# A decoder layer with sampled cross attention: the second pass of its interpolation weights on GpSimd instead of ScalarE

## The chip, the cores and the metric

One core of one Trainium2 chip. The time is that of the program on the device in microseconds (us), the median of the runs of one kernel; lower is better. TensorE does matmuls, VectorE, ScalarE and GpSimd elementwise work. Each engine takes its own instructions in order, and the engines wait for one another by semaphores. In the rows PE is TensorE, DVE is VectorE, ACT is ScalarE, POOL is GpSimd.

## What is computed

A decoder layer over 8 batches of 256 tokens of 256 features, each with a context of up to 120 rows. A delta-rule attention with multi-scale depthwise convolutions, a gate, an output projection and a layer-norm come first; then a deformable cross attention; then a mixture of 8 experts and a last layer-norm. The change touches the cross attention, in short:

```python
k, v = ctx @ Wk + bk, ctx @ Wv + bv              # 120 rows, 16 heads of 16
loc = wrap(offset(q) + ref + position)           # one position for each token, head and k = 0..4
x = loc * S2 / (S2 - 1) - 0.5
# linear interpolation of the rows m = 0..119 of k and v at x
g = sum over m of max(0, 1 - |x - m|) * (k, v)[m]
score_k = (q . g_k) / 4;  out = softmax over k of score_k, times g_v
```

## The kernel before

Everything is written by hand: one program for each engine, semaphores, and a table that sets the order. Stage A of a batch is its attention, T its 98 convolution taps, B its cross attention with the sampling, R the rest of the cross attention and the routing, F the projections and short convolutions of a later batch. They run skewed: A of batch i+1, B of batch i, R of batch i-1 and F of batch i+2 are interleaved segment by segment. `SEGMENTS` names the segments, `BESIDE` gives each one of B, R, F and T a place among A's segments, and every engine's generator yields at these names, so the table fixes each engine's order. Batches 2 to 5 run in a hardware loop, the others unrolled; the experts follow when all batches are through.

Sampling in stage B. TensorE spreads the positions of eight heads over 120 partitions and subtracts the row number: `distances(k, half, part)`, two heads to a PSUM bank, four banks for each `half`, on two banks in turn. ScalarE reads each bank with an absolute value into `nhat[half]` (120 partitions x 2048 elements). When all four are read, `weights(k, half)` turns the tile in place into max(0, 1 - |x - m|):

```python
act.activation(nhat[half][:, :, :], nhat[half][:, :, :], ACT.Relu, scale=-1.0,
               bias=1.0).then_inc(sem["nhat"], 1)
```

Then TensorE multiplies it by the key/value table `tab` (`gathers`), ScalarE reads the product out into `gT`, TensorE transposes it (`turn_gathered`) and ScalarE reads it into `gs`. GpSimd multiplies keys by queries (`products(i, k)`, tile `prod`), and VectorE sums that up into scores (`score`, line L1548). With five k and two halves there are ten `weights` for each batch.

VectorE carries the taps (L1252, `acc`), each a multiply-add with two inputs in SBUF. It also evicts the steps of a blocked matrix inverse in stage A (tiles `Tb` and `Ta`, L1278). GpSimd carries squares, masks, `rrms` and `rstd` (a power -0.5, L1686) and the four scatters of a batch to the experts.

Of the kernel before, what the change touches and what calls it, by code (L numbers as in the profile page):

```python
# [193 lines left out]
def decoder_layer(nc, x_tok, xT, ctxT, mask, wqkv, wb, convw, msw, kmix, cmix, fw1, fw1s, fb1, fw2,  # L194
# [11 lines left out]
    with ctx:  # L206
# [20 lines left out]
        Bk = bank_ring(ctx, nc, "B", B_USES, psum[4:6])  # L227
# [736 lines left out]
        def _(act):  # L964
# [87 lines left out]
            def stage_b(i):  # L1052
                yield "x1T"
                read_out(Bk, i, "x1T", x1T[:, :, :], halves)
                yield "Qc"
                bank = wait_filled(Bk, act, i, "Qc")
                for m in range(2):
                    last = nc.scalar.activation(QT[:, m, :], bank[:, m * T:(m + 1) * T],
                                                ACT.Identity, bias=bq_sb[:, m:m + 1])
                last.then_inc(was_read(Bk, "Qc"), 1)  # L1060
                yield "Qt"

                at_least(act, sem["prod"], total("prod", i, 0))
                read_out(Bk, i, "Qt", Qs[:, :, :], halves, scale=0.5 * XD ** -0.5)

                def distances(k, half, part):
                    for j in (2 * part, 2 * part + 1):
                        read_out(Bk, i, f"dist{k}{half}_{j}", nhat[half][:, 2 * j:2 * j + 2, :],
                                 lambda b: b[0:S2, :].rearrange("p (m t) -> p m t", m=2), ACT.Abs)

                def weights(k, half):

                    wait_read(Bk, act, i, f"dist{k}{half}_2", f"dist{k}{half}_3")
                    act.activation(nhat[half][:, :, :], nhat[half][:, :, :], ACT.Relu, scale=-1.0,  # L1074
                                   bias=1.0).then_inc(sem["nhat"], 1)

                yield "first0"

                at_least(act, G["filled"], i * G["uses"])
                distances(0, 0, 0)  # L1080
                distances(0, 0, 1)
                weights(0, 0)
                yield "first1"
                distances(0, 1, 0)
                distances(0, 1, 1)
                weights(0, 1)
                for k in range(NK - 1):
                    for half in range(2):
                        yield f"gather{k}{half}"
                        read_out(G, i, f"chan{k}_{half}", gT[half][:, :, :], halves)  # L1090
                        yield f"dist{k}{half}"
                        distances(k + 1, half, 0)
                        yield f"hats{k}{half}"
                        if half:
                            if k == 0:

                                at_least(act, sem["actx"], total("actx", i, 0))
                            if k > 1:
                                act.wait_ge(sem["prod"], total("prod", i, k - 1))
                            read_out(G, i, f"gather{k}_0", samples(0, k), keys_values)  # L1100
                        distances(k + 1, half, 1)
                        if half:
                            read_out(G, i, f"gather{k}_1", samples(1, k), keys_values)
                        weights(k + 1, half)

            def stage_r(i):
                for half in range(2):
# [70 lines left out]
        def _(dve):  # L1178
# [205 lines left out]
            def stage_b(i):  # L1384
# [33 lines left out]
                for n, use in enumerate(("Kt", "Vt")):  # L1418
                    bank = wait_filled(Bk, dve, i, use)
                    dve.scalar_tensor_tensor(tab[:, :, n, :],  # L1420
                                             bank[0:S2, 0:D].rearrange("p (h d) -> p h d", h=XH),
                                             (1.0, 0.5)[n],
                                             xb_sb[0:S2, n, :].rearrange("p (h d) -> p h d", h=XH),
                                             ALU.mult, ALU.add)\
                        .then_inc(was_read(Bk, use), 1)
                for k in range(NK - 2):
                    yield f"gather{k + 1}0"
# [250 lines left out]
        def _(pool):  # L1678
# [65 lines left out]
            def products(i, k):  # L1744

                for c in range(NC):
# [3 lines left out]
                pool.tensor_tensor(prod[k % 2][:, :, :, :], gs[:, :, k % 2, :, :],  # L1750
                                   split(Qs[:, :, :], XH), ALU.mult).then_inc(sem["prod"], 1)

            def stage_b(i):
                for k in range(NK - 1):
                    if k == 3:

                        yield "gather30"
                        pool.wait_ge(sem["x1"], total("x1", i, 2))
                        if not (isinstance(i, int) and i == 0):
                            wait_read(R, pool, i - 1, "xout")  # L1760
                        pool.tensor_tensor(res[:, :, :], x1[:, :, :],
                                           xb_sb[:, 2, :].unsqueeze(1).broadcast_to([P, NC, D]),
                                           ALU.add).then_inc(sem["res"], 1)
                    yield f"hats{k}1"
                    if k == 0:
                        wait_read(Bk, pool, i, "Qt")
                        at_least(pool, sem["scr_last"], total("scr_last", i, 0))
                    products(i, k)
# [148 lines left out]
```

## Time and profile before

| what | us |
|---|---|
| median of 3 runs | 1642.81 (1638.8 to 1644.34) |
| the profiled execution, its own time | 1635.19 |
| its span from first to last instruction | 1633.4 |
| busy in the span: TensorE matmul | 1269.8 |
| VectorE | 1057.3 |
| ScalarE | 739.6 |
| GpSimd | 390.1 |

The span runs from the first to the last instruction. An engine's busy time is the sum of its instructions; matmuls are pipelined, so a busy TensorE is not one at its peak. A releaser is what ended an engine's idle time, inferred from semaphores.

### The profile page before, as it was taken

The numbers are of one execution on the slowest core, as the hardware profiler recorded it, in microseconds if no ns is written. First come the engines' busy times: TensorE is split into PE (matmuls) and PEld (weight loads), VectorE is DVE, ScalarE is ACT, GpSimd is POOL, SyncE is SP. The second block draws the span as 40 slices with busy tenths as digits, with TensorE's granted clock in tenths as the row PEclk, the third lists the DMA queues.
The fourth block names the chain that finished last, engine by engine and source line by source line (L and its number), as shares of the span: only waits on it lengthen the run. The fifth ranks groups of instructions, "written<-read, shape, count | busy, mean of one in ns | idle before, by whom it ended". The sixth has DMA issues, their size and how long they took to land. (4 is left out here: it accounts for less than half of the span.)

```text
span 1633.4 us, 24753 instructions
## 1 busy us (share of the span) xinstructions
PE 1269.8 (78%) x8512; PEld 1053.7 (65%) x8512; DVE 1057.3 (65%) x2387; ACT 739.6 (45%) x1185; POOL 390.1 (24%) x301
## 2 busy tenths in 40 slices
PE   5875888688778768876886787687767279999992
PEld 4764776576657557755765675576544269999992
DVE  4965965885678378748855884785242456676764
ACT  1321764465355636554654555365349032333320
POOL 3202203311411241133113212411112203332223
PEclk7895997798789788878997798889667589999996
DMA  7100000000000000000000000000020014445314
GB/s 297 42 1 21 7 1 20 8 21 1 28 7 15 1 28 10 10 20 8 20 0 23 11 14 0 22 7 14 28 85 13 14 50 101 102 128 141 94 20 122
DMA packets 37798, 63.59 MB, mean 39 GB/s; under 512 B 8573, under 2 KB 27494, under 8 KB 34762
## 3 DMA queue, kind: packets, MB, share of 16 engines
q1 hardware_dynamic: 28250, 44.75, 8.3%
q0 software_dynamic: 9456, 17.71, 4.8%
q8 instruction: 46, 0.75, 0.2%
q14 instruction: 46, 0.38, 0.1%
HBM read 39.36 MB, written 22.09 MB: 38 GB/s over the span
## 5 line engine op out<-in xcount | busy, mean ns | idle before, releaser
L1252 DVE SCALAR_TENSOR_TENSOR acc<-vpad,msw,acc 128x256 f32<-128x256 f32 x736 | 327.4, 512 | 5.1
L967 ACT ACTIVATE nhat<-bank 120x512 f32<-120x512 f32 x320 | 174.1, 600 | 83.8 <-PE bank L556 83.1
L556 PE MATMUL bank<-ixp,sel 97*120 97x256 bf16 x640 | 132.4, 333 | 62.2 <-ACT nhat L967 48.5
L1074 ACT ACTIVATE nhat<-nhat 120x2048 f32<-120x2048 f32 x80 | 153.3, 1916 | 4.4
L556 PEld LDWEIGHTS bank<-ixp,sel 97*120 97x120 bf16 x640 | 86.8, 162 | 96.4 <-ACT nhat L967 71.0
L1750 POOL TENSOR_TENSOR prod<-gs,Qs 128x512 f32<-128x512 f32 x40 | 51.8, 1295 | 388.9 <-ACT gs L967 251.4
L967 ACT ACTIVATE W<-bank 128x512 f32<-128x512 f32 x168 | 95.8, 598 | 102.5 <-PE bank L556 56.4
L556 PE MATMUL bank<-w_part,hT_part 128*128 128x256 f32 x1152 | 140.1, 283 | 0.0
L556 PEld LDWEIGHTS bank<-w_part,hT_part 128*128 128x128 f32 x1152 | 138.7, 192 | 0.0
L556 PE MATMUL bank<-xeT_part,w_part 128*128 128x512 f32 (+1 forms) x768 | 135.8, 338 | 1.5 <-DVE xeT_part L1562 1.5
L1800 POOL DMA_INDIRECT y_rows<-ye,yrow_i x48 | 77.3, 1610 | 223.2 <-DVE ye L1612 215.5
L556 PEld LDWEIGHTS bank<-xeT_part,w_part 128*128 128x128 f32 x768 | 118.5, 190 | 18.3 <-issue 1.9
L556 PE MATMUL bank<-Tb,W 128*128 128x128 f32 x384 | 67.0, 347 | 44.6 <-DVE Tb L1278 44.6
L556 PE MATMUL bank<-nhat,tab 120*32 120x256 f32 x1280 | 100.2, 438 | 1.8 <-ACT nhat L1074 1.8
L559 PE MATMUL bank<-masks,W 128*128 128x128 f32 x288 | 51.2, 320 | 63.7 <-DVE W L1353 33.0
L967 ACT ACTIVATE h<-bank,b 128x512 f32<-128x512 f32 (+1 forms) x128 | 72.0, 581 | 54.4 <-PE bank L556 45.0
L556 PEld LDWEIGHTS bank<-Tb,W 128*128 128x128 f32 x384 | 62.3, 254 | 49.0 <-issue 48.8
L559 PEld LDWEIGHTS bank<-masks,W 128*128 128x128 f32 x288 | 38.0, 163 | 73.6 <-DVE W L1353 35.7
L1548 DVE TENSOR_REDUCE sc<-prod 128x32 f32<-128x512 f32 x40 | 27.3, 682 | 87.3 <-POOL prod L1750 87.2
L559 PE MATMUL bank<-masks,gT 128*128 128x128 f32 x320 | 62.2, 337 | 21.0 <-ACT gT L967 21.0
L967 ACT ACTIVATE gT<-bank 128x512 f32<-128x512 f32 x80 | 47.3, 593 | 66.9 <-PE bank L556 66.9
L559 PEld LDWEIGHTS bank<-masks,gT 128*128 128x128 f32 x320 | 49.6, 178 | 30.3 <-issue 26.7
(253 smaller groups left out, 2501.6 us busy)
## 6 DMA issues: line engine op xcount, KB each, us to landing
w<-in_w SPq DMA_DIRECT2D x16, 1024.0 KB, 9.0
expert_in<-gs POOLq DMA_DIRECT2D x6, 1056.0 KB, 12.4
xe<-expert_in SPq DMA_DIRECT2D x8, 792.0 KB, 6.1
xT<-in_xT SPq DMA_DIRECT2D x8, 256.0 KB, 2.9
xT_fusion<-in_xT SPq DMA_DIRECT2D x8, 256.0 KB, 2.5
x_tok<-in_x_tok SPq DMA_DIRECT2D x8, 256.0 KB, 2.6
y_rows<-x SPq DMA_DIRECT2D x8, 256.0 KB, 2.5
fx<-y_rows SPq DMA_DIRECT2D x8, 256.0 KB, 4.0
```

The costliest lines, as they stand in the source:

```text
L556: return nc.tensor.matmul(o, lhsT, rhs, start=first, stop=last)
L559: return nc.tensor.transpose(o, a, eye if ident is None else ident)
L967: nc.scalar.activation(dst, view(bank), func, **kw).then_inc(was_read(ring, use), 1)
L1074: act.activation(nhat[half][:, :, :], nhat[half][:, :, :], ACT.Relu, scale=-1.0, bias=1.0).then_inc(sem["nhat"], 1)
L1252: ins = dve.scalar_tensor_tensor(dst, src, w, dst, ALU.mult, ALU.add)
L1548: count_in(dve.tensor_reduce(sc[:, :, k, :], prod[k % 2][:, :, :, :], AX.X, ALU.add), name)
L1750: pool.tensor_tensor(prod[k % 2][:, :, :, :], gs[:, :, k % 2, :, :], split(Qs[:, :, :], XH), ALU.mult).then_inc(sem["prod"], 1)
L1800: pool.indirect_dma_start(out=y_dram, out_offset=bass.IndirectOffsetOnAxis(ap=yrow_i[j][:, t:t + 1], axis=0), in_=ye[j][:, t, :], in_offse ...
```

## The change

The ten `weights` of a batch leave ScalarE. GpSimd makes them as min(|x - m|, 1) - 1, which is the old value with its sign turned, and VectorE makes the key/value tables with the sign turned too, so the products are the same. On GpSimd the instructions stand at the segments `first0`, `first1` and `hats00` to `hats31`.

```diff
-                def weights(k, half):
-
-                    wait_read(Bk, act, i, f"dist{k}{half}_2", f"dist{k}{half}_3")
-                    act.activation(nhat[half][:, :, :], nhat[half][:, :, :], ACT.Relu, scale=-1.0,
-                                   bias=1.0).then_inc(sem["nhat"], 1)
-
...
-                weights(0, 0)
...
-                weights(0, 1)
...
-                        weights(k + 1, half)
...
-                                             (1.0, 0.5)[n],
+                                             (-1.0, -0.5)[n],
...
-                                             ALU.mult, ALU.add)\
+                                             ALU.mult, ALU.subtract)\
...
+            def weights(i, k, half):
+
+                wait_read(Bk, pool, i, f"dist{k}{half}_2", f"dist{k}{half}_3")
+                pool.nop(nofuse=True)
+                pool.tensor_scalar(nhat[half][:, :, :], nhat[half][:, :, :], 1.0, 1.0, ALU.min,
+                                   ALU.subtract).then_inc(sem["nhat"], 1)
+
             def stage_b(i):
+                for half in range(2):
+                    yield f"first{half}"
+                    weights(i, 0, half)
...
+                    yield f"hats{k}0"
+                    weights(i, k + 1, 0)
                     yield f"hats{k}1"
+                    weights(i, k + 1, 1)
```

The first place is GpSimd's queue at the end of a period, in the unrolled one before the loop (`o3`, `o2` belong to the gate of stage A; line numbers differ by the edit). Before:

```order
L1761 TENSOR_TENSOR x1_bo<-x1,xb 128x512
L1730 TENSOR_TENSOR o3<-vt,wts 128x512
L1735 TENSOR_TENSOR o2<-W2_1 128x512
L1686 TENSOR_TENSOR rrms<-rms,minus_half 128x8
L1750 TENSOR_TENSOR prod1<-gs,Qs 128x512
L1686 TENSOR_TENSOR rstd<-ve,minus_half 128x2
```

And now:

```order
L1762 TENSOR_TENSOR x1_bo<-x1,xb 128x512
L1721 TENSOR_TENSOR o3<-vt,wts 128x512
L1726 TENSOR_TENSOR o2<-W2_1 128x512
L1748 TENSOR_SCALAR nhat0<-nhat0 120x2048
L1677 TENSOR_TENSOR rrms<-rms,minus_half 128x8
L1748 TENSOR_SCALAR nhat1<-nhat1 120x2048
L1741 TENSOR_TENSOR prod1<-gs,Qs 128x512
L1677 TENSOR_TENSOR rstd<-ve,minus_half 128x2
```

`weights(4,0)` stands ahead of `rrms`, and `weights(4,1)` ahead of the product of k = 3. The second place is GpSimd's queue in the first half of a period. Before:

```order
L1750 TENSOR_TENSOR prod0<-gs,Qs 128x512
L1775 TENSOR_TENSOR gs<-gs,sce 128x1280
L1686 TENSOR_TENSOR rstd2<-ve2,minus_half 128x2
L1750 TENSOR_TENSOR prod0<-gs,Qs 128x512
L1788 DMA expert_in<-x2,sslot_i 6144x264 x4
L1750 TENSOR_TENSOR prod1<-gs,Qs 128x512
```

And now:

```order
L1741 TENSOR_TENSOR prod0<-gs,Qs 128x512
L1779 TENSOR_TENSOR gs<-gs,sce 128x1280
L1748 TENSOR_SCALAR nhat0<-nhat0 120x2048
L1748 TENSOR_SCALAR nhat1<-nhat1 120x2048
L1677 TENSOR_TENSOR rstd2<-ve2,minus_half 128x2
L1748 TENSOR_SCALAR nhat0<-nhat0 120x2048
L1748 TENSOR_SCALAR nhat1<-nhat1 120x2048
L1741 TENSOR_TENSOR prod0<-gs,Qs 128x512
L1792 DMA expert_in<-x2,sslot_i 6144x264 x4
L1748 TENSOR_SCALAR nhat0<-nhat0 120x2048
L1748 TENSOR_SCALAR nhat1<-nhat1 120x2048
L1741 TENSOR_TENSOR prod1<-gs,Qs 128x512
```

Six passes are in this stretch; the product of k = 0 is behind the first four of them, and the scatters (DMA) are ahead of the last two. The third place is ScalarE's queue at the kernel mix of stage A (its read-out is `W0_0`). Before:

```order
L967 ACTIVATE W0_0<-bank2 128x512
L967 ACTIVATE nhat0<-bank4 120x512
L967 ACTIVATE nhat0<-bank5 120x512
L1074 ACTIVATE nhat0<-nhat0 120x2048
L967 ACTIVATE gT1<-bank7 128x512
L967 ACTIVATE nhat1<-bank4 120x512
L967 ACTIVATE nhat1<-bank5 120x512
```

And now:

```order
L967 ACTIVATE W0_0<-bank2 128x512
L967 ACTIVATE nhat0<-bank4 120x512
L967 ACTIVATE nhat0<-bank5 120x512
L967 ACTIVATE gT1<-bank7 128x512
L967 ACTIVATE nhat1<-bank4 120x512
L967 ACTIVATE nhat1<-bank5 120x512
```

The read-out of `gT1` moves up by one pass. VectorE's, TensorE's and SyncE's orders stay as they were.

## Rows read from the trace of the kernel before

**Rows 1.** Chain that ended last: its first piece (start us, us, what).

```profile
1179.15 0.75 DVE x L1381 x2
```

**Rows 2.** By stretch: length, busy PE, PEld, DVE, ACT, POOL; granted clock, DMA share, GB/s.

```profile
577.90:730.60 152.70, 118.43 (x813) 95.27 (x812) 104.97 (x252) 79.55 (x129) 37.15 (x28) 0.86 0.04 12
```

**Rows 3.** Waits, 577.9 to 730.6 us: total us, times, longest us.

```profile
PE bank L556 <- DVE Tb L1278: 6.4, 3, 2.8
...
DVE sc L1548 <- POOL prod L1750: 8.4, 2, 5.7
```

**Rows 4.** VectorE in time: start us, us, instruction; last its group on the page.

```profile
616.02 3.24 DVE L1252 SCALAR_TENSOR_TENSOR acc<-vpad,msw,acc 128x256 f32<-128x256 f32 x8
...
636.25 2.07 DVE L1252 SCALAR_TENSOR_TENSOR acc<-vpad,msw,acc 128x256 f32<-128x256 f32 x5
...
643.47 2.22 DVE L1252 SCALAR_TENSOR_TENSOR acc<-vpad,msw,acc 128x256 f32<-128x256 f32 x4
...
654.21 7.20 DVE L1252 SCALAR_TENSOR_TENSOR acc<-vpad,msw,acc 128x256 f32<-128x256 f32 x18
...
L1252 DVE SCALAR_TENSOR_TENSOR acc<-vpad,msw,acc 128x256 f32<-128x256 f32 x736 | 327.4, 512 | 5.1
```

**Rows 5.** ScalarE in order of time, same columns.

```profile
617.42 1.91 ACT L1074 ACTIVATE nhat<-nhat 120x2048 f32<-120x2048 f32 x1
...
635.29 1.91 ACT L1074 ACTIVATE nhat<-nhat 120x2048 f32<-120x2048 f32 x1
...
642.60 1.92 ACT L1074 ACTIVATE nhat<-nhat 120x2048 f32<-120x2048 f32 x1
...
685.59 1.91 ACT L1074 ACTIVATE nhat<-nhat 120x2048 f32<-120x2048 f32 x1
...
695.40 1.92 ACT L1074 ACTIVATE nhat<-nhat 120x2048 f32<-120x2048 f32 x1
...
697.67 0.36 ACT L967 ACTIVATE gst<-bank 12x256 f32<-12x256 f32 x1
...
720.57 1.08 ACT L967 ACTIVATE nhat<-bank 120x512 f32<-120x512 f32 x2 [0.20 <-PE bank L556]
```

**Rows 6.** TensorE in order of time, idle time before and releaser in brackets.

```profile
655.00 1.07 PE L556 MATMUL bank<-nhat,tab 120*32 120x256 f32 x16
...
688.13 1.09 PE L559 MATMUL bank<-masks,gT 128*128 128x128 f32 x4 [2.15 <-ACT gT L967]
...
694.13 1.92 PE L556 MATMUL bank<-xT,wqkv 128*128 128x256 f32 x8
```

**Rows 7.** Groups by line on GpSimd: busy us, mean ns | idle before.

```profile
L1707 POOL TENSOR_TENSOR vb<-vt,beta 128x512 f32<-128x512 f32 x8 | 8.4, 1046 | 0.0
...
L1710 POOL TENSOR_TENSOR kb<-kn,beta 128x256 f32<-128x256 f32 x8 | 5.0, 623 | 0.0
...
L1699 POOL TENSOR_SCALAR sums<-sums 128x16 f32<-128x16 f32 x8 | 2.1, 263 | 24.4 <-DVE sums L1262 18.6 <-issue 5.8
...
L1815 POOL MEMSET gs<- 128x2112 f32 x1 | 1.9, 1857 | 0.1
```

**Rows 8.** VectorE and GpSimd in order of time near 592 us.

```profile
591.48 2.69 POOL L1717 TENSOR_TENSOR Tb<-W,masks 128x512 f32<-128x512 f32 x2 [8.66 <-DVE W L1278]
...
591.91 3.72 DVE L1252 SCALAR_TENSOR_TENSOR acc<-vpad,msw,acc 128x256 f32<-128x256 f32 x5
```

**Rows 9.** GpSimd in order of time, 640 to 725 us.

```profile
642.95 1.28 POOL L1750 TENSOR_TENSOR prod<-gs,Qs 128x512 f32<-128x512 f32 x1 [12.39 <-ACT gs L967]
...
713.50 1.04 POOL L1735 TENSOR_TENSOR o<-W 128x512 f32<-128x512 f32 x1 [2.08 <-DVE W L1344]
...
715.62 1.67 POOL L1686 TENSOR_TENSOR rrms<-rms,minus_half 128x8 f32<-128x8 f32 x1 [1.07 <-DVE rms L1349]
...
722.36 1.27 POOL L1750 TENSOR_TENSOR prod<-gs,Qs 128x512 f32<-128x512 f32 x1 [5.08 <-ACT gs L967]
```

**Rows 10.** Chain that ended last, by line.

```profile
by line: PE bank L556 18.6%; PE bank L559 1.3%; ACT nhat L1074 0.9%; ACT nhat L967 0.8%; issue 0.7%; DMA xe<-expert_in 0.4%; SPq L467 0.3%; DVE fbn L1370 0.3%; DVE actx L1463 0.3%; DVE fo L1381 0.3%; ACT gT L967 0.2%; DMA y_rows<-ye,yrow_i 
```

## The prediction

> **What bounds the kernel now.** I read the table of busy time by stretch first. Seven periods run one after another, each with the attention of one batch (stage A, with the convolution taps) beside the sampling of the batch before it (stage B); the last stage A ends with its layer-norm at 1179.15 us [rows 1]. In one turn of the hardware loop, 152.7 us, TensorE is busy 118.4 us, VectorE 105.0, ScalarE 79.6, GpSimd 37.2 [rows 2]. No engine is full, so the period is a chain that hops between engines, and the waits of TensorE say where. In the first half of the period it waits for VectorE's evictions: three waits of 6.4 us in all for the `Tb` tiles alone [rows 3]. VectorE is late there not because of what it is fed but because its order puts runs of convolution taps (L1252, two SBUF inputs) ahead of those evictions: 8 taps in 3.24 us, 5 in 2.07, 4 in 2.22, 18 in 7.20 [rows 4]. So between about 616 and 662 us of this period VectorE sets the pace; in the second half it is a chain through all four.
>
> ScalarE's pass that the change takes away is 1.91 us each time [rows 5], ten a batch, 80 in all: 153 us of ScalarE's busy time. What that is worth is decided by where ScalarE's queue holds up somebody. The matmuls that read the weights do not: the `weights(1,1)` pass ends at 644.5 and its gathers start at 655.00, 10.5 us later [rows 5, 6], and the passes before and after it in the period, walked in the same way, have about as much or more. So a later pass costs TensorE nothing; a freed ScalarE helps only where some other read-out stands behind the pass.
>
> **What the pass costs on GpSimd.** The trace has no one-input GpSimd instruction of this size. Nearest rows: a MEMSET of 2112 elements is 1857 ns (0.88 ns an element, nothing read), a TENSOR_SCALAR of 16 elements is 263 ns, and the two-input products are 623 ns at 256 and 1046 ns at 512 elements, which is 1.65 ns an element and 0.2 us fixed [rows 7]. From below, 2048 elements at the MEMSET's rate are 1.80 us; from above, at the two-input slope, 0.2 + 2048 x 0.00165 = 3.6 us. The instruction reads one operand, so I take it nearer the MEMSET: 1.80 plus 0.15 us, about half of what the small TENSOR_SCALAR takes as a whole, L = 1.95 us, the same as ScalarE's 1.91. The Trainium skill (GPSIMD Engine Reference, Engine selection) says that one-input work runs there at roughly line rate; its section on side-by-side cycle accounting has 1.8 cycles an element at 1.2 GHz as a best case for a plain loop, by which 2048 elements would take an estimated 3.1 us; no run here shows which holds. For the hand-over from ScalarE I add nothing, as the old pass had such a wait too.
>
> **What it does to VectorE.** The two engines disturb each other. While GpSimd ran two `Tb` products (591.48 for 2.69 us), five taps took 3.72 us where eight elsewhere take 3.24, that is 1.7 us more than 5 x 0.40 [rows 4, 8]. A tap that meets a GpSimd instruction stands still until it ends. The Trainium skill (SBUF — State Buffer, Who interferes with whom) makes this a rule: a VectorE instruction with two SBUF inputs and a GpSimd instruction that reads SBUF exclude each other for the whole instruction, whichever came first. By that rule one input on GpSimd's side is enough, which speaks against this change; the sum below would be the same, and without the rule it is the first rival.
>
> I place each new pass where ScalarE's last read-out of its four banks ends, which is where the old one started [rows 5], or where GpSimd comes free:
> - `weights(0,0)`: behind the `gs` product of stage R; VectorE is in one-input reductions. 0.
> - `weights(0,1)`: 617.42, in the middle of the 8 taps. The taps stop for L: +1.95, and the `Tb` eviction behind them is one TensorE waits for.
> - `weights(1,0)`: 635.3 to 637.25; taps are due at 636.25 [rows 4]: +1.0, before the next `Tb` eviction.
> - `weights(1,1)`: 642.35 to 644.3; taps due at 643.47: +0.85. The product `prod` (642.95 before, 1.28 us [rows 9]) now stands behind it and stops the taps once more for 1.25 where it had cost 2.22 - 1.67 = 0.55: +0.7.
> - `weights(2,0)`: GpSimd is issuing its four scatters then; after them it falls in the 18 taps: +1.95, before the third `Tb` eviction.
> - `weights(2,1)`, (3,0), (3,1): VectorE has evictions from PSUM, nothing, and reductions. 0.
>
> That is +6.45 us where TensorE already waits for VectorE.
>
> **What it does to GpSimd's queue.** Two instructions behind the new passes are on the chain. `weights(4,0)` is placed behind the square `o` (713.50, 1.04 us) and ahead of `rrms`, which started at 715.62: 714.6 + 1.95 = 716.6, so `rrms`, on which VectorE's and TensorE's output projection hang, is +1.0 late. `weights(4,1)` is ready when ScalarE's last bank is read, 720.57 + 1.08 [rows 5], and runs to about 723.7; `prod` behind it had started at 722.36 [rows 9], +1.35, and VectorE, which already waits 8.4 us in two waits for `prod` [rows 3], has the residual sum of stage A queued behind that reduction. Together +2.35.
>
> **What a free ScalarE gives back.** At two places somebody stands behind the old pass. The pass at 685.59 holds up the read-out of `gT`, for which TensorE idles 2.15 us at 688.13 with the channel mix queued behind it [rows 5, 6]: -1.9. The pass at 695.40 holds up `pre` and then `gst` at 697.67; without it `pre` could start when its matmuls end, 694.13 + 1.92 = 696.05, instead of 697.2 [rows 5, 6]: -1.1. Elsewhere (656 us for example) what it would save lies under VectorE's taps. Together -3.0.
>
> **Sum.** A period changes by 6.45 + 2.35 - 3.0 = +5.8 us; seven make +40.6. After the eighth attention batch there are no taps, and the chain of work that ended last shows ScalarE on it: the removed line holds 0.9% of 1633.4, 14.7 us [rows 10]. There the two halves can overlap on two engines, but GpSimd's scatters stand before `weights(2,0)` and each product behind a pass; of the bounds 0 and -14.7 I take -6. Total +34.6. The profiled execution took 1635.2 us, 0.5% under the median of 1642.8; on the one base it gives 1669.8, on the other 1677.4. I forecast 1675 us.
>
> **Rivals.** (1) A one-input GpSimd instruction doesn't stop the taps. Then the 6.45 us go, a period is -0.65, and with the -6 at the end the kernel is 10.5 us faster: 1632. For it: no row has this pair. Against: everything two-input is stopped, and nothing suggests that a second read is what does it. It decides for faster as soon as the loss on taps is under 3.0 - 2.35 = 0.65 us a period plus 0.9 (the 6 us over seven), so about 1.5. Chance 0.1.
> (2) The pass costs 3.6 us. The six terms grow by 1.65 each: +9.9 a period, 15.7 x 7 = 110, nothing at the end: about 1750. An L of 2.5 would be 9.1 a period, about 1703. Chance 0.15 for L above 2.8.
> (3) Half of what the taps lose is taken up by VectorE's own idle places in that stretch (it waits for TensorE there too, and a tap has no deadline before the kernel mix at 680): 2.6 a period, +12, about 1655. Against: each of the four losses stands directly ahead of an eviction. Chance 0.2.
> (4) Forecast, L between 1.8 and 2.8: 1660 to 1712. Chance 0.55.
>
> **Numbers.** The likeliest case alone has 1660 to 1712. To hold 8 in 10 the range takes in (3) and the lower part of (2): 1642 to 1730. A difference of 0.3% (5 us) is about what a measurement can tell here. Faster by more: most of (1), 0.09. Within: the rest of it and the low end of (3), 0.08. Slower: 0.83.
>
> **What would show it.** A GpSimd line of 80 TENSOR_SCALARs with a mean near 2 us alone (stretched where it waits for a tap); L1252's mean of 512 ns [rows 4] up by the stopped time (4 x 1.6 x 7 = 45 us over 736, to about 575 ns); VectorE's busy time a period up by about 6 us; TensorE's waits for `Tb` longer; `rrms` and the last `prod` each directly behind a pass; the wait for `gT` at the channel mix gone. I am wrong if the tap's mean doesn't move (rival 1), if the pass is far over 2 us (2), or if the taps lose and the period doesn't grow (3).

## The result and the profile after

The changed kernel takes 1934.42 us (median of 4 runs, 1928.01 to 1945.98) against 1643.57 for the kernel before (4 runs, 1638.8 to 1656.46): ratio 1.1763, 95% interval 1.167 to 1.1856. The forecast of 1675 us and its range to 1730 were far too low. The profiled execution, 1945.98 us, has a span of 1943.8 us.

Groups of the page after, as in [rows 4] (line, engine, operation, count | busy us, mean ns | idle before):

```profile
L1748 POOL TENSOR_SCALAR nhat<-nhat 120x2048 f32<-120x2048 f32 x80 | 587.4, 7350 | 163.6 <-ACT nhat L967 163.4
L1243 DVE SCALAR_TENSOR_TENSOR acc<-vpad,msw,acc 128x256 f32<-128x256 f32 x736 | 428.0, 648 | 5.1
...
L1539 DVE TENSOR_REDUCE sc<-prod 128x32 f32<-128x512 f32 x40 | 27.3, 682 | 165.2 <-POOL prod L1741 165.2
...
L1204 DVE TENSOR_SCALAR y<-pre,convw 128x256 f32<-128x256 f32 x48 | 77.1, 1647 | 14.9 <-ACT pre L967 14.9
```

The first row is the answer in one number: a pass is 7.35 us and not the 1.95 that I took. The taps' mean went from 512 ns [rows 4] to 648. The reductions `sc` take 682 ns as before, but wait 165.2 us for GpSimd's products (87.2 before).

One turn of the loop, with the columns of [rows 2], and the waits in it (as [rows 3]):

```profile
883.04:1072.99 189.95, 126.60 (x813) 104.02 (x814) 142.31 (x252) 61.60 (x118) 113.15 (x38) 0.77 0.03 10
```

```profile
PE bank L556 <- DVE Tb L1269: 18.3, 3, 12.1
...
DVE sc L1539 <- POOL prod L1741: 14.9, 2, 12.1
```

The turn is 190.0 us for 152.7. The three `Tb` waits grew from 6.4 to 18.3 us, the two waits for `prod` from 8.4 to 14.9. VectorE in that turn, in order of time:

```profile
926.94 5.13 DVE L1243 SCALAR_TENSOR_TENSOR acc<-vpad,msw,acc 128x256 f32<-128x256 f32 x8
...
933.61 4.28 DVE L1243 SCALAR_TENSOR_TENSOR acc<-vpad,msw,acc 128x256 f32<-128x256 f32 x4
...
948.04 5.45 DVE L1243 SCALAR_TENSOR_TENSOR acc<-vpad,msw,acc 128x256 f32<-128x256 f32 x5
...
954.83 6.47 DVE L1491 CAST topf<-topi 128x16 f32<-128x16 uint32 x1
...
1023.05 8.18 DVE L1204 TENSOR_SCALAR y<-pre,convw 128x256 f32<-128x256 f32 x2 [0.73 <-ACT pre L967]
...
1049.36 6.25 DVE L1340 TENSOR_SCALAR rms<-rms 128x8 f32<-128x8 f32 x1
```

Not only taps stand still. A CAST of 16 elements takes 6.47 us, two TENSOR_SCALARs of 256 elements 8.18, one of 8 elements 6.25: each has one SBUF input and is stopped until a pass ends. I had looked only at the taps, and at the two places in the queue. GpSimd beside it (the answer to [rows 9]):

```profile
947.14 14.13 POOL L1748 TENSOR_SCALAR nhat<-nhat 120x2048 f32<-120x2048 f32 x2 [4.77 <-ACT nhat L967]
...
1016.94 14.15 POOL L1748 TENSOR_SCALAR nhat<-nhat 120x2048 f32<-120x2048 f32 x2 [6.61 <-ACT nhat L967]
...
1048.51 7.08 POOL L1748 TENSOR_SCALAR nhat<-nhat 120x2048 f32<-120x2048 f32 x1
1055.69 1.67 POOL L1677 TENSOR_TENSOR rrms<-rms,minus_half 128x8 f32<-128x8 f32 x1
1061.88 7.08 POOL L1748 TENSOR_SCALAR nhat<-nhat 120x2048 f32<-120x2048 f32 x1 [4.51 <-ACT nhat L967]
1068.94 1.25 POOL L1741 TENSOR_TENSOR prod<-gs,Qs 128x512 f32<-128x512 f32 x1
```

For the taps it depends on who comes first. One tap that comes into a pass, and then the run of 18 taps into which a pair of passes comes:

```profile
992.20 7.07 POOL L1748 TENSOR_SCALAR nhat<-nhat 120x2048 f32<-120x2048 f32 x1
992.23 4.73 DVE L1243 SCALAR_TENSOR_TENSOR acc<-vpad,msw,acc 128x256 f32<-128x256 f32 x1
...
978.04 7.21 DVE L1243 SCALAR_TENSOR_TENSOR acc<-vpad,msw,acc 128x256 f32<-128x256 f32 x18
980.05 19.21 POOL L1748 TENSOR_SCALAR nhat<-nhat 120x2048 f32<-120x2048 f32 x2 [0.28 <-ACT nhat L967]
```

A tap that comes into a pass is stopped, but not to its end: it is done at 996.96, 2.3 us before the pass ends (999.27), and so are 32 of the 35 taps that a pass stretched in this run; the next taps go on beside it. And 18 taps that are already running are not stopped at all (7.21 us, 7.20 before [rows 4]): there the pass waits, and the pair takes 19.21 us for 14.13.

The undisturbed pass is 7.08 us. `rrms` and the last `prod` start in the moment in which a pass ends, as forecast. The CAST (954.83 to 961.30) ends with the two passes that run from 947.14 to 961.27. The `Tb` eviction stands behind it and behind the stopped taps of 948.04, and TensorE behind the eviction:

```profile
965.18 3.75 PE L556 MATMUL bank<-Tb,W 128*128 128x128 f32 x16 [12.06 <-DVE Tb L1269]
...
1038.20 3.59 PE L556 MATMUL bank<-fw,W 128*128 128x12 f32 x16 [7.07 <-ACT W L1042]
```

The second wait comes from the stopped `y` at 1023.05: `y`, then `th` on ScalarE, then the Gelu `W`, for which TensorE waits 7.07 us.

### The profile page after: what moved, and what is told of

Read it like the earlier page. It is cut to its first block and busy times, and to the rows that moved or that the text cites. A ratio compares the mean times of both kernels' runs of the same rounds, so it can differ in the third digit from the quotient of the medians.

```text
span 1943.8 us, 24753 instructions
## 1 busy us (share of the span) xinstructions
PE 1327.9 (68%) x8512; PEld 1109.8 (57%) x8512; DVE 1318.6 (68%) x2387; ACT 597.9 (31%) x1105; POOL 984.0 (51%) x381
## 5 line engine op out<-in xcount | busy, mean ns | idle before, releaser
L1748 POOL TENSOR_SCALAR nhat<-nhat 120x2048 f32<-120x2048 f32 x80 | 587.4, 7350 | 163.6 <-ACT nhat L967 163.4
L1243 DVE SCALAR_TENSOR_TENSOR acc<-vpad,msw,acc 128x256 f32<-128x256 f32 x736 | 428.0, 648 | 5.1
L556 PE MATMUL bank<-Tb,W 128*128 128x128 f32 x384 | 76.5, 381 | 138.5 <-DVE Tb L1269 138.4
L556 PEld LDWEIGHTS bank<-Tb,W 128*128 128x128 f32 x384 | 71.6, 288 | 143.0 <-issue 143.0
L1539 DVE TENSOR_REDUCE sc<-prod 128x32 f32<-128x512 f32 x40 | 27.3, 682 | 165.2 <-POOL prod L1741 165.2
L556 PE MATMUL bank<-nhat,tab 120*32 120x256 f32 x1280 | 110.1, 474 | 33.0 <-POOL nhat L1748 33.0
L1683 POOL TENSOR_TENSOR th<-qk 128x512 f32<-128x512 f32 x16 | 18.2, 1135 | 146.7 <-DVE qk L1214 146.7
L1792 POOL DMA_INDIRECT expert_in<-x,sslot_i x32 | 39.3, 1228 | 95.4 <-DVE tok L1533 88.1
L1204 DVE TENSOR_SCALAR y<-pre,convw 128x256 f32<-128x256 f32 x48 | 77.1, 1647 | 14.9 <-ACT pre L967 14.9
```

The lines of the kernel that those rows point to most:

```text
L556: return nc.tensor.matmul(o, lhsT, rhs, start=first, stop=last)
L1204: ins = dve.tensor_scalar(y[:, t, hf, :], src, w, None, ALU.mult)
L1243: ins = dve.scalar_tensor_tensor(dst, src, w, dst, ALU.mult, ALU.add)
L1539: count_in(dve.tensor_reduce(sc[:, :, k, :], prod[k % 2][:, :, :, :], AX.X, ALU.add), name)
L1683: pool.tensor_tensor(sq[:, t, :, :], qk[:, t, :, :], qk[:, t, :, :], ALU.mult)\
L1748: pool.tensor_scalar(nhat[half][:, :, :], nhat[half][:, :, :], 1.0, 1.0, ALU.min, ALU.subtract).then_inc(sem["nhat"], 1)
```

## The experiments

Twelve kernels were run. To see where a kernel loses, I cut every period in four at rows of VectorE, and took the mean over the seven periods: **start** (from the residual norm's `x<-o,mv,rstd` to `W<-bank,nbeta`), **inverse** (to the last `Tb` eviction; the taps lie here), **mix** (to `W<-W,wts`; channel mix, fusion and gates) and **output** (to the next `x<-o,mv,rstd`; `rrms` and the last `prod` lie here). The seven periods together are read from one row of a tile's view (count: min/median/max ns, first and last start us), here before and after:

```profile
L1381 DVE TENSOR_SCALAR x<-o,mv,rstd x16: 404/410/414, 142.9 to 1179.5; 128x256 f32<-128x256 f32 x16
```

```profile
L1372 DVE TENSOR_SCALAR x<-o,mv,rstd x16: 405/410/415, 142.7 to 1455.1; 128x256 f32<-128x256 f32 x16
```

(1179.5 - 142.9) / 7 = 148.1 us and (1455.1 - 142.7) / 7 = 187.5 us. "Tail" is the span behind the last `x<-o,mv,rstd`, less the 453.9 us of before. Each ratio is against the runs of before on the same chip. The stages come from one profiled execution of each kernel, and two executions differ: dve30 and dve_tail have the same instructions in these periods, yet differ by 3.1 us a period, most of it in start and mix. The profiled execution of before (1635.2 us) is itself 7 to 10 us under its medians, that of dve30 15 us. So a difference of 1 to 2 us a period in those two stages says little by itself.

| kernel | median us | ratio (95%) | start | inverse | mix | output | period | tail |
|---|---|---|---|---|---|---|---|---|
| before | 1643 to 1646 | 1 | 15.7 | 66.8 | 48.1 | 17.5 | 148.1 | 0 |
| after | 1934.4 | 1.176 (1.167 to 1.186) | +1.5 | +15.0 | +10.2 | +12.5 | +39.4 | +34.8 |
| nopass | 1582.7 | 0.966 (0.958 to 0.974) | 0 | +0.3 | -6.0 | -0.1 | -5.7 | -13.1 |
| fast | 1649.2 | 1.004 (1.001 to 1.007) | +1.0 | +3.6 | -4.5 | +2.1 | +2.2 | -2.5 |
| one_op | 1853.1 | 1.126 (1.119 to 1.133) | +1.9 | +13.6 | +3.1 | +9.1 | +27.7 | +17.6 |
| chunks | 1812.8 | 1.105 (1.099 to 1.111) | +1.8 | +6.0 | -0.8 | +13.4 | +20.4 | +34.8 |
| ahead | 1887.4 | 1.150 (1.144 to 1.156) | +0.5 | +14.6 | +6.8 | +8.5 | +30.5 | +32.0 |
| chunks_ahead | 1727.6 | 1.050 (1.044 to 1.056) | -0.2 | +4.5 | -3.7 | +7.4 | +8.0 | +37.6 |
| shadow_ms | 1835.6 | 1.117 (1.110 to 1.125) | +1.9 | +3.0 | +5.6 | +13.5 | +24.0 | +34.0 |
| shadow_ts | 1962.9 | 1.193 (1.184 to 1.203) | +1.8 | +17.5 | +12.3 | +10.9 | +42.6 | +26.2 |
| dve30 | 1648.3 | 1.004 (1.001 to 1.007) | 0 | +0.1 | -0.2 | 0 | -0.1 | -0.7 |
| dve30_31 | 1592.1 | 0.968 (0.963 to 0.972) | +0.5 | +0.3 | -7.2 | -0.1 | -6.5 | -2.2 |
| dve_tail | 1653.5 | 1.005 (1.002 to 1.009) | +1.0 | +0.5 | +1.5 | 0 | +3.0 | -7.6 |

**price.** The pass measured by itself.

```diff
+            a3 = pa[0:S2, :].rearrange("p (h t) -> p h t", h=8)
+            probe(pool.memset(pa[:, :], 0.5))
...
+            probe(pool.tensor_scalar(a3, a3, 1.0, 1.0, ALU.min, ALU.subtract))
...
+            probe(pool.tensor_scalar(pb[0:S2, :], pa[0:S2, :], 1.0, 1.0, ALU.mult, ALU.add))
```

> The kernel before, with a row of GpSimd instructions behind its last one, alone on the chip, each waiting for the one before: TENSOR_SCALAR with min and subtract over 120 x 2048 in place and into another tile, over 1024 and 512 elements, then with one operation (min, add, mult, max), with mult and add, with subtract and mult, a copy and a product of two inputs. In the profile of the changed kernel the pass is 7.08 us at its shortest, where I had forecast 1.95 and at most 3.6. Theory A (the two operations cost it, whichever they are: 3.4 ns an element, no fixed part to speak of): min and subtract 7.1, 3.6 and 1.8 us for 2048, 1024, 512; one operation about half, 3.5 to 4; mult and add 7.1 too. Theory B (min is what is slow): min alone 5 us or more, mult and add 2 to 3.6 us. Theory C (7.08 us is contention with VectorE in the kernel): alone it takes under 4 us.

GpSimd in order of time: min and subtract in place; the same to another tile, then with 1024 and 512 elements; min, add and mult alone; mult and add; a copy; a two-input product.

```profile
1631.16 7.11 POOL L1853 TENSOR_SCALAR w<-w 120x2048 f32<-120x2048 f32 x1
1638.35 7.08 POOL L1854 TENSOR_SCALAR w<-w 120x2048 f32<-120x2048 f32 x1
1645.51 3.62 POOL L1855 TENSOR_SCALAR w<-w 120x1024 f32<-120x1024 f32 x1
1649.22 1.92 POOL L1856 TENSOR_SCALAR w<-w 120x512 f32<-120x512 f32 x1
1651.22 5.36 POOL L1857 TENSOR_SCALAR w<-w 120x2048 f32<-120x2048 f32 x1
1656.66 5.37 POOL L1858 TENSOR_SCALAR w<-w 120x2048 f32<-120x2048 f32 x1
1662.12 5.38 POOL L1859 TENSOR_SCALAR w<-w 120x2048 f32<-120x2048 f32 x1
1667.58 1.90 POOL L1860 TENSOR_SCALAR w<-w 120x2048 f32<-120x2048 f32 x1
1669.55 1.89 POOL L1861 COPY w<-w 120x2048 f32<-120x2048 f32 x1
1671.52 3.60 POOL L1862 TENSOR_TENSOR w<-w 120x2048 f32<-120x2048 f32 x1
```

The pass is 7.1 us with nobody beside it: the length is the instruction's own, not a stop. It is proportional to the elements: (7.08 - 3.62) / 1024 = 3.4 ns each. The same instruction with multiply and add is 1.90 us, a copy 1.89, and the two-input product 3.60, as my upper bound had it. So one input and one pass over the tile say nothing about the price: the operations do. None of the three theories is right as it stands. C is out, and so is A, since multiply and add is fast; of B the two numbers came (5.36 and 1.90), but its reason is not right, as add alone and mult alone are as slow as min. Max alone took 5.36 us too, subtract and mult 7.09.

**nopass.** The pass left out on both engines; the gathers take |x-m| as it stands, so the weights are not those of the reference.

```diff
-                    act.activation(nhat[half][:, :, :], nhat[half][:, :, :], ACT.Relu, scale=-1.0,
-                                   bias=1.0).then_inc(sem["nhat"], 1)
...
-                        pe.wait_ge(sem["nhat"], total("nhat", i, 2 * k + half + 1))
+                        wait_read(Bk, pe, i, f"dist{k}{half}_2", f"dist{k}{half}_3")
```

> The kernel before with the second pass left out altogether: the gathers use |x - m| as it is and wait for the read-outs of the banks. This is what a free ScalarE is worth if nothing takes its place. My term: -3.0 us a period at two places, seven periods, and up to -14.7 us at the end: 1643.6 - 21 - 6 to -14.7 = 1608 to 1617. Rival: ScalarE's passes sit in more of the chain than the two places, then it is under 1600; or what is saved is taken up by VectorE's order, then it is within 5 us of 1640.

-62 us, more than I expected, and under the 1600 of the first rival: a period gives 5.7 and not 3.0, all of it in mix, and the tail 13.1. The two places that I had named are the right ones, but each gives more, as the clock shows below (dve30).

**shadow_ts and shadow_ms.** The kernel before, with idle work on GpSimd at the places of the passes: a TENSOR_SCALAR (min, subtract) of 1792 elements, or 13 MEMSETs of 448. ScalarE still makes the weights, so nothing of the computation changes.

```diff
+                pool.tensor_scalar(scratch[:, :], source, 1.0, 1.0, ALU.min,
+                                   ALU.subtract).then_inc(sem["shadow"], 1)
...
+                for n in range(13):
+                    pool.memset(scratch[:, :], 0.5).then_inc(sem["shadow"], 1)
```

> The kernel before, ScalarE's passes as they were, and on GpSimd at the places of the changed kernel a TENSOR_SCALAR (min, subtract) of 120 x 1792 from a table of constants into a spare tile that nobody reads (8-bit, as there is no room for more). So VectorE is stopped and GpSimd's queue is held up, but no gather waits for it. If it takes 3.45 ns an element it is 6.2 us, 0.88 of the real one. Theory A (the loss comes from stopped VectorE instructions and from what stands behind the pass on GpSimd, and hardly from gathers waiting): (37 us a period + 3.0 that ScalarE had given back) x 0.88 x 7 = +246, about 1890. Rival (the gathers wait for the late weights, and that is most of it): under 1760.

> As the run with the idle TENSOR_SCALARs, but GpSimd is held at each of the ten places by 13 MEMSETs of 448 elements instead, which read nothing: some 0.5 us each with the wait between them, 6 to 7.5 us in all. Only GpSimd's queue is late. Theory A (VectorE stopped at its two-input and two-port instructions is two thirds of the loss, 22.7 us a period by TensorE's waits, and the queue one third, rrms 6.6 and prod 5.9): 12.5 x 7 = +87, about 1730, and the taps keep their mean of 512 ns. Rival (it is all queue): as slow as the TENSOR_SCALARs, 1870 or more. Second rival (a write alone stops VectorE too): the taps' mean rises to some 640 ns.

Both are slower than the kernel before with ScalarE unchanged and no gather waiting for them, so it is GpSimd's work itself that costs. Both came out above what I expected (1963 us for 1890, 1836 for 1730). The idle work and the taps in the first, the taps in the second:

```profile
L1760 POOL TENSOR_SCALAR scratch<-xwT 120x1792 uint8<-120x1792 f32 x80 | 522.9, 6536 | 190.1 <-ACT nhat L968 186.7 <-POOL scratch L1760 3.3
L1253 DVE SCALAR_TENSOR_TENSOR acc<-vpad,msw,acc 128x256 f32<-128x256 f32 x736 | 436.4, 660 | 5.1
```

```profile
L1253 DVE SCALAR_TENSOR_TENSOR acc<-vpad,msw,acc 128x256 f32<-128x256 f32 x736 | 333.0, 520 | 5.1
```

With MEMSETs the taps keep 520 ns (512 before, 660 in the first kernel), so VectorE isn't stopped, and inverse loses 3.0 us where the other loses 17.5. Output, where GpSimd's queue decides, loses 13.5 and 10.9. So there are two costs, in different parts of the period. The comparison isn't clean for what a MEMSET does to a tap, since its pieces are also short; the next kernels cut the real pass.

**fast.** The changed kernel with multiply by -1 and add 1: the price I had assumed, at the places of the change.

```diff
-                pool.tensor_scalar(nhat[half][:, :, :], nhat[half][:, :, :], 1.0, 1.0, ALU.min,
-                                   ALU.subtract).then_inc(sem["nhat"], 1)
+                pool.tensor_scalar(nhat[half][:, :, :], nhat[half][:, :, :], 1.0, -1.0, ALU.mult,
+                                   ALU.add).then_inc(sem["nhat"], 1)
```

> The changed kernel with the two operations of each pass replaced by multiply by -1 and add 1, which took 1.90 us where it was timed alone against 7.11 for min and subtract; it leaves out the cut at zero, so the weights are not those of the reference. Everything else stands where the change put it. This is the length that the prediction assumed. Theory A, that only the price of the pass was wrong and the other terms held: 6 x 1.90 - 5.85 = +5.6 us a period, 39 for seven, -6 at the end, about 1677. Theory B, that ScalarE gives back what the run without any pass showed (5.7 us a period and 13 outside): 6.2 + 2.3 - 5.7 = +2.8 a period, +20, -13, about 1652. Theory C, that the stopping of VectorE and the queue cost much more per microsecond of pass than I had: over 1700. Mean of a tap by A and B 560 to 580 ns.

```profile
L1243 DVE SCALAR_TENSOR_TENSOR acc<-vpad,msw,acc 128x256 f32<-128x256 f32 x736 | 363.1, 560 | 5.1
L1748 POOL TENSOR_SCALAR nhat<-nhat 120x2048 f32<-120x2048 f32 x80 | 179.1, 2240 | 263.4 <-ACT nhat L967 263.3
```

1649 us, as theory B had it. 285 of the 291 us that the change costs hang on which two operations the instruction has.

**one_op.** As fast, with min alone (the subtraction is left out).

```diff
-                pool.tensor_scalar(nhat[half][:, :, :], nhat[half][:, :, :], 1.0, 1.0, ALU.min,
-                                   ALU.subtract).then_inc(sem["nhat"], 1)
+                pool.tensor_scalar(nhat[half][:, :, :], nhat[half][:, :, :], 1.0, None, ALU.min).then_inc(sem["nhat"], 1)
```

> The changed kernel with only the first operation of each pass, min with 1; it leaves out the subtraction, so the weights are not those of the reference. Timed alone this instruction took 5.36 us, against 1.90 (the run with multiply and add) and 7.11. If the loss is proportional to the length of the pass all the way, the line through those two runs gives 1649 + (5.36 - 1.90) / (7.11 - 1.90) x (1934 - 1649) = 1838, 1820 to 1860. If there is a length from which the waits begin to add up (a pass longer than the slack before its gathers, 10.5 us for the two of a pair), the time lies under that line: 1720 to 1800.

1853 us, near the line and within its range. From 1.9 us on the loss is 204 us for 3.46 us more of pass (59 each), then 81 for 1.75 (46 each). A length from which it only begins would have put this kernel well under the line; it lies a little above it.

**chunks.** Each pass in four instructions of 512 elements.

```diff
+                for n in range(4):
+                    part = nhat[half][:, 2 * n:2 * n + 2, :]
+                    pool.tensor_scalar(part, part, 1.0, 1.0, ALU.min,
+                                       ALU.subtract).then_inc(sem["nhat"], 1)
```

> The changed kernel with each pass cut into four instructions of 512 elements (1.92 us each where timed alone, 7.7 together). Nothing is left out. If VectorE is stopped for a whole instruction of GpSimd and gets its turn between two, a single blocked instruction waits 1.9 us and not 7, but a run of taps gets one tap through for each piece, so that GpSimd too is held: 1900 to 1950, the mean of a tap near 750 ns or above, and the stretched rows of 4 to 8 us for single CAST and TENSOR_SCALAR instructions fall to 2 to 3. If VectorE loses every such turn, the stretched rows stay and the time is 1940 to 2000.

```profile
680.80 3.60 DVE L1243 SCALAR_TENSOR_TENSOR acc<-vpad,msw,acc 128x256 f32<-128x256 f32 x8
```

```profile
678.40 15.46 POOL L1750 TENSOR_SCALAR nhat<-nhat 120x512 f32<-120x512 f32 x8
```

Better than either expectation: 1813 us. GpSimd holds on for longer (15.46 us for a pair, 14.2 uncut), yet the eight taps beside it take 3.60 us, 5.13 in the uncut kernel, 3.24 before. The taps' mean is 565 ns (648 uncut, 512 before), and the CAST's and `rms`'s medians are back at 174 and 171 ns. I had expected one tap for each piece; VectorE gets several in, for the reason seen above. The piece at 682.17 and the tap that it stops:

```profile
682.17 2.07 POOL L1750 TENSOR_SCALAR nhat<-nhat 120x512 f32<-120x512 f32 x1
682.38 0.84 DVE L1243 SCALAR_TENSOR_TENSOR acc<-vpad,msw,acc 128x256 f32<-128x256 f32 x1
```

The tap is done at 683.22, 1.0 us before the piece (73 of the 97 stretched taps here are), and the next ones run beside the rest of it. Inverse and mix get back 9.0 and 11.0 of what they had lost; output, the queue's part, gets nothing. So the stopped VectorE is worth at least 19 us a period (39.4 - 20.4), since the taps are not quite free yet, and it comes from the length of one instruction, not from their sum.

**ahead and chunks_ahead.** GpSimd's order turned: every product ahead of the half-1 pass, `rrms` ahead of the pass of (4,0); once with whole passes, once with cut ones.

```diff
                     yield f"hats{k}0"
-                    weights(i, k + 1, 0)
+                    if k < 3:
+                        weights(i, k + 1, 0)
                     yield f"hats{k}1"
-                    weights(i, k + 1, 1)
+                    if k == 3:
+                        weights(i, k + 1, 0)
...
                     products(i, k)
+                    weights(i, k + 1, 1)
```

> The changed kernel with the same ten passes a batch, but on GpSimd every product is put ahead of the pass of the half 1 that stood before it, and the pass of (4,0) behind rrms. Nothing is left out. If what stood behind the passes in GpSimd's queue makes up most of the loss (some 24 us of 39 a period, as the run with MEMSETs in their places says), at least half of that comes back here, 12 us a period or more: under 1850. If the stopping of VectorE makes the most of it, or if the lateness only moves to the gathers behind the later passes: 1880 to 1940.

> The passes cut into four and, besides, every product and rrms ahead of the pass that stood before them. Nothing is left out. Cutting alone gave 1813, the order alone 1887, from 1934. If stopping and queue are two separate costs, their gains add up: 1813 - 47 = 1766, 1750 to 1785. If what is left in the cut kernel is the queue alone, more comes back: 1690 to 1750. If the gathers of TensorE now wait for the passes, as they did in the reordered kernel, nearly nothing: 1790 to 1815.

The order alone gives 47 us (8.9 a period), less than the 12 a period of the first expectation and inside the second. In the cut kernel it gives 85 us (12.4 a period): 1728 us lies under the 1750 to 1785 of two costs that add up, and inside the 1690 to 1750 of a queue that is all that is left. Output falls only to +7.4: `rrms` no longer waits there, the passes behind it now hold up the last `prod` and `rstd`. Between them the two cures take back 207 us of 291; of what remains, the tail has 37.6 us.

**dve30, dve30_31, dve_tail.** The kernel before, with one or two passes a batch on VectorE; the names are those of the passes (for the last batch, the second tuple).

```diff
+DVE_PASSES, DVE_LAST = ((3, 0),), ((3, 0),)                      # dve30
+DVE_PASSES, DVE_LAST = ((3, 0), (3, 1)), ((3, 0), (3, 1))        # dve30_31
+DVE_PASSES, DVE_LAST = ((3, 0),), ((1, 1), (2, 1), (3, 0), (3, 1), (4, 1))  # dve_tail
...
+                        if (k + 1, half) in dve_passes(i):
+                            yield f"hats{k}{half}"
+                            wait_read(Bk, dve, i, f"dist{k + 1}{half}_2", f"dist{k + 1}{half}_3")
+                            dve.nop(nofuse=True)
+                            dve.tensor_scalar(nhat[half][:, :, :], nhat[half][:, :, :], 1.0, 1.0,
+                                              ALU.min, ALU.subtract).then_inc(sem["nhat_v"], 1)
```

> The kernel before with one pass of the ten, (3,0), taken from ScalarE and given to VectorE as min and subtract; the sign is turned back where ScalarE reads gT. VectorE waits for GpSimd and others there, and the read-out of gT, for which TensorE waits 2.15 us a period, no longer stands behind the pass. Nothing is left out. By my sum 1.9 us a period, -13 to -15 us: about 1630. If a VectorE instruction of 2048 elements costs more than 2 us there, or delays the reductions behind it, no change or slower: 1645 to 1660.

> The kernel before with two passes, (3,0) and (3,1), on VectorE (1.23 us each there, 1.92 on ScalarE). Nothing is left out. With (3,0) alone the stretch from the third to the fourth score reduction was 20.9 us instead of 25.3, and the next one 15.1 instead of 7.6, with the granted clock at 0.50. If the clock gives and takes like this again, 1640 to 1655, no gain. If the second pass takes TensorE over the place where the clock fell, 5 us a period come back: 1605 to 1620.

> As with (3,0) alone on VectorE, and in the last batch, where VectorE has no taps, the passes (1,1), (2,1), (3,0), (3,1) and (4,1). Nothing is left out. The kernel without any pass was 13.1 us shorter behind the last period; half of the passes go here, so about 6 us under the run with (3,0) alone (1648): 1640 to 1644. If the tail doesn't wait for ScalarE, 1648 as there.

```profile
L1455 DVE TENSOR_SCALAR nhat<-nhat 120x2048 f32<-120x2048 f32 x16 | 19.6, 1222 | 14.6 <-ACT nhat L984 14.6
```

VectorE makes the same pass in 1.22 us (the row is from dve30_31). With (3,0) alone nothing is gained, where I expected 13 to 15 us. With (3,1) too the gain is 3.2%, more than either of my expectations, and that kernel beats before and after: 1592.05 us (6 runs, 1583.1 to 1595.67). Why one is worth nothing and two 6.5 us a period shows in mix, from the last `Tb` eviction to `W<-W,wts`: before, then dve30, then dve30_31 (columns of [rows 2]).

```profile
661.33:709.82 48.49, 42.19 (x269) 33.44 (x270) 27.04 (x63) 25.76 (x42) 6.04 (x5) 0.87 0.00 0
```

```profile
658.17:708.06 49.89, 45.60 (x269) 33.60 (x268) 28.07 (x65) 24.66 (x44) 6.35 (x5) 0.81 0.00 0
```

```profile
649.53:691.60 42.07, 38.73 (x268) 30.64 (x268) 30.32 (x66) 21.88 (x40) 6.76 (x5) 0.96 0.00 0
```

The same matmuls take 42.2, 45.6 and 38.7 us at a granted clock of 0.87, 0.81 and 0.96. TensorE in time, one row of before and then dve30:

```profile
689.01 3.62 PE L556 MATMUL bank<-cmix,W 128*128 128x256 f32 x8
...
681.78 1.89 PE L573 MATMUL bank<-cmix,W 128*128 128x256 f32 x8
...
688.80 1.59 PE L573 MATMUL bank<-xT_fusion,fw 128*128 128x256 f32 x4 [2.15 <-ACT gst L984]
...
691.47 2.08 PE L573 MATMUL bank<-xT_fusion,fw 128*128 128x256 f32 x4
```

The channel mix runs at 2.4 GHz (1.89 us at a granted clock of 1.00, where before it was 3.62 at 0.50, that is 1.2 GHz), so the wait for `gT` is gone; but TensorE still waits 2.15 us for `gst`, and from there the clock is at the lower level: 2.08 us for four matmuls that take 1.13 before and in dve30_31. From 693 to 708 us the granted clock is 0.50. In dve30_31 the wait for `gst` is 0.56 us and the clock stays up:

```profile
680.22 1.13 PE L573 MATMUL bank<-xT_fusion,fw 128*128 128x256 f32 x4 [0.56 <-ACT gst L984]
```

dve30's mix is 42.4 us in one period (granted clock 0.97) and 51.9 in another (0.78), with VectorE and ScalarE as busy, so the loss depends on where the clock falls, not on the pass. dve_tail frees the tail by 7.6 us, 6.9 more than dve30, as expected (6), but its periods are 3.0 us longer than before's with the same programme as dve30's: five of seven mixes take 51.1 to 51.9 us, at 0.78 to 0.80. As a whole it is at 1653 us for the 1640 to 1644 that I expected.

## Why the prediction was wrong

**The step that failed is the price.** "The instruction reads one operand, so I take it nearer the MEMSET: 1.80 plus 0.15 us": measured 7.08 us alone, 3.6 times that, and twice the upper bound of 3.6. The bounds were unsound in kind: both rows carried at most one cheap operation, and the trace had no large instruction with min or with two operations. Even one operation on one input takes 5.36 us, more than the bound. The row of 16 elements [rows 7] couldn't show it: at 3.4 ns an element, 16 are 0.05 us. The Trainium skill (GPSIMD Engine Reference, Engine selection) has one-input work at roughly line rate; the trace disagrees for this instruction (7.08 us) and agrees for multiply-and-add (1.90). The same page of the Trainium skill (side-by-side cycle accounting) has a best case of 1.8 cycles an element, an estimated 3.1 us; that is above the 1.90 and well under the 7.08. The rival that carried this risk, (2), stopped at half the true length; its mechanism was the one that came.

**The rest of the sum was too high at the length it assumed.** In fast (L = 1.90):
- taps: forecast 4 x 1.90 - 1.35 = +6.3 a period, measured +3.6 in inverse (no pass lies in start). The taps' own time grows by (363.1 - 327.4) / 8 = 4.5 us a batch. What is missing is the stop at `weights(2,0)`: I had "it falls in the 18 taps: +1.95", and it is the pass that waits:

```profile
664.86 7.21 DVE L1243 SCALAR_TENSOR_TENSOR acc<-vpad,msw,acc 128x256 f32<-128x256 f32 x18
666.74 7.09 POOL L1748 TENSOR_SCALAR nhat<-nhat 120x2048 f32<-120x2048 f32 x1 [0.17 <-ACT nhat L967]
```

- queue (`rrms`, last `prod`): forecast 2 x 1.90 - 1.55 = +2.3, measured +2.1 in output.
- ScalarE's give-back: forecast -3.0, measured -4.5 (-6.0 with no pass at all). I had counted the waits, and not that TensorE's matmuls behind them then run at the upper clock (3.62 against 1.89 us for the eight of the channel mix).
- tail: forecast -6, measured -2.5.

That gives +2.2 a period for the +5.6 forecast. The kernel is at 1649 us, inside the range of 1642 to 1730; but by the medians the passes cost 7 us where this sum has 33, so at 1.9 us a pass the change would have slowed the kernel by 0.4% and not by 2%.

**The same sum at the true length comes near, with the wrong parts.** At 7.08 us it is 6 x 7.08 - 5.85 = +36.6 a period (measured +39.4), 256 us in seven, and with -6 for the tail 1885 to 1893 us for 1934. Its queue term, 2 x 7.08 - 1.55 = 12.6, is what output shows (+12.5). That it comes near is luck. Its taps, 27.0, are too many: their time grows by (428.0 - 327.4) / 8 = 12.6 us a batch, since a tap is let go 2.3 us before the pass ends and the 18 taps aren't stopped; inverse loses 15.0, with the CAST `topf` (6.47 us) among it, which the sum did not have. And what I had put at zero is not: the passes (2,1), (3,0) and (3,1) meet VectorE in "evictions from PSUM, nothing, and reductions", and those indeed aren't stopped (`sc` 682 ns before and after), but (2,1) comes so late that it stops a tap (992.23 above), and beside the other two stand the `y` multiplications (8.18 us), so that mix loses 10.2 instead of gaining 3.0. chunks shows that this is the stop, since it gives 11.0 of it back; its mix is still 5.2 above that of nopass, about what shadow_ms, where taps aren't stopped, loses there (5.6).

**The tail** is the second term that failed: -6 forecast, +34.8 measured. With 1.9 us passes GpSimd has room there; with 7.08 it becomes the bound, two passes and a product (15.4 us) for every pair:

```profile
1523.78 14.17 POOL L1748 TENSOR_SCALAR nhat<-nhat 120x2048 f32<-120x2048 f32 x2
1537.92 1.27 POOL L1741 TENSOR_TENSOR prod<-gs,Qs 128x512 f32<-128x512 f32 x1
```

There "a later pass costs TensorE nothing" fails too: behind 1455 us its gathers wait for the weights seven times, 28.8 us in all (total us, times, longest us):

```profile
PE bank L556 <- POOL nhat L1748: 28.8, 7, 6.8
```

These waits alone don't explain the tail, though: in shadow_ms and shadow_ts no gather waits for GpSimd, and the tail grows by 34.0 and 26.2 us as well. The products behind the long work are enough for it.

Rival (2) had "nothing at the end" for a long pass, which repeated this error.

**What held:** that a one-input GpSimd instruction stops the taps (rival 1 is out: 560 ns in fast, 648 after, for 512), the two queue places, and that the wait for `gT` at the channel mix goes. What did not hold is "stands still until it ends". The Trainium skill (SBUF — State Buffer, Who interferes with whom) has the shared ports held by one of the two for a whole instruction. The trace agrees for the CAST, whose stop ends with the pass (961.30 and 961.27 us above). It does not agree for the taps, which are let go 2.3 us earlier; there the measurement decides.

**What stays open.** The gain of the reordering grew from 47 to 85 us once the passes were cut; I haven't separated how much of that is the clock (mean 0.796 in ahead, 0.828 in chunks_ahead). Why a tap is let go before the pass ends, and by how much for which instruction, no run was made for.

## What to carry to other kernels

Before an operation moves to GpSimd, time that very instruction there, with its operations and its size; a bound from other instructions did not hold here, as min alone took 5.36 us where the two-input product took 3.60. Then ask for each VectorE instruction beside it, small one-input ones too, what it costs if it stands still for the whole length, for each GpSimd instruction behind it who waits, and where a long run of taps will hold up the new instruction itself. Where GpSimd must do long work, several short instructions disturbed VectorE far less here than a long one, though they took longer in sum. Here the cheap place was VectorE, at a point where two neighbouring waits of TensorE go together.

## What the runs showed of the hardware

- GpSimd, TENSOR_SCALAR of 120 x 2048 f32: 7.08 to 7.11 us with min and subtract, 5.36 to 5.38 with min, add or mult alone, 1.90 with mult and add together. Two operations cost a third of what one does, if they are these two. ScalarE's activation takes 1.92, VectorE's min and subtract 1.22.
- A GpSimd pass of 7.08 us holds up VectorE's CAST of 16 elements for 6.3 us and a TENSOR_SCALAR of 8 for 6.1 us (174 and 171 ns otherwise). Reductions (682 ns) and evictions from PSUM (687 ns) aren't touched.
- A tap that comes into a 7.08 us pass is done 2.3 us before the pass ends (32 of 35), one that comes into a 1.9 us piece with the same operations 1.0 us before (73 of 97); in fast each of the 25 stretched taps ends 0.3 us behind the pass. A pass that comes into a run of 18 taps waits for them (1.90 us become 7.09).
- With one wait of TensorE shortened (dve30, in the period shown) its clock fell behind the next wait, of 2.15 us, and stayed at the lower level for the next 15 us (granted 0.50), and the gain was lost; with both shortened (dve30_31) it stayed up.
